# First attention: who copies a tile's output out of PSUM, ScalarE or VectorE

**Trace summary.** One profiled execution on the slowest core, in us unless ns is written; L12 is line 12 of the kernel. 1 busy time (PEld: TensorE's weight loads), 2 busy tenths in 40 slices (PEclk: granted clock), 3 DMA queues, 4 the chain that ended last, 5 costly groups with the idle time before them and its releaser, 6 DMA issues. The chain is left out here.

```text
span 2854.7 us, 68423 instructions
## 1 busy us (share of the span) xinstructions
PE 2664.2 (93%) x24258; PEld 1790.8 (63%) x24258; DVE 2322.4 (81%) x4777; ACT 2152.9 (75%) x3215; POOL 975.9 (34%) x890
## 2 busy tenths in 40 slices
PE   5879999999999999989899999999999969999998
PEld 2343333333333333336589898888888859999997
DVE  6939999998999999986577777777777757999997
ACT  1269999999999999972267776767777756777775
POOL 1300000000000000001135454444445457999987
PEclk9999999999999999999999999999999979999999
DMA  2279301010101030002100000000000017787775
GB/s 108 78 204 329 97 2 31 2 31 2 31 2 31 2 90 2 2 1 74 54 11 24 25 23 25 23 25 23 27 23 27 21 56 228 226 229 221 222 218 133
DMA packets 169627, 212.66 MB, mean 74 GB/s; under 512 B 15984, under 2 KB 153840, under 8 KB 167344
## 3 DMA queue, kind: packets, MB, share of 16 engines
q1 hardware_dynamic: 154944, 190.58, 22.0%
q0 software_dynamic: 14448, 19.14, 3.3%
HBM read 133.49 MB, written 76.19 MB: 73 GB/s over the span
## 5 line engine op out<-in xcount | busy, mean ns | idle before, releaser
L520 ACT ACTIVATE big<-ps,big 128x1024 f32<-128x1024 f32 x1024 | 1049.7, 1263 | 23.3 <-PE ps L618 20.5
L618 PE MATMUL ps<-big 128*32 128x512 f16 x8192 | 578.7, 381 | 59.8 <-ACT big L520 29.8
L618 PEld LDWEIGHTS ps<-big 128*32 128x32 f16 x8192 | 198.3, 96 | 601.7 <-ACT big L520 298.0
L631 PE MATMUL ps<-big 128*32 128x512 f32 x4096 | 528.6, 592 | 0.4 <-ACT big L520 0.4
L1090 POOL TENSOR_TENSOR w_parts<-extra,w_parts 128x512 fp32r<-128x512 f32 x256 | 329.9, 1293 | 437.5 <-ACT w_parts L1322 435.1
L580 DVE TENSOR_TENSOR big<-big 128x1024 f32<-128x1024 f32 x320 | 391.9, 1225 | 72.7 <-ACT big L520 60.5
L582 DVE TENSOR_TENSOR big<-big 128x1024 f32<-128x1024 f32 x320 | 396.4, 1239 | 11.0
L484 POOL COPY big<-big 128x512 f32 (+1 forms) x16 | 22.4, 1401 | 1073.0 <-DVE big L561 1073.0
L1734 POOL TENSOR_TENSOR e_parts<-big,e_parts 128x512 fp32r<-128x512 f32 x228 | 306.7, 1828 | 17.0 <-ACT e_parts L1827 17.0
L1155 PE MATMUL ps<-v_hi,w_parts 128*128 128x256 f32 x1024 | 305.9, 299 | 0.0
L1157 PE MATMUL ps<-v_hi,w_parts 128*128 128x256 f32 x1024 | 290.7, 284 | 0.0
(11 more groups left out here) (207 smaller groups left out, 5864.2 us busy)
## 6 DMA issues: line engine op xcount, KB each, us to landing
big<-w_in SPq DMA_DIRECT2D x78, 1024.0 KB, 7.5
x_slots<-big SPq DMA_DIRECT2D x34, 1040.0 KB, 12.3
big<-qk_scr SPq DMA_DIRECT2D x64, 256.0 KB, 6.4
big<-x_slots SPq DMA_DIRECT2D x39, 260.0 KB, 2.7
qk_scr<-big SPq DMA_DIRECT2D x64, 128.0 KB, 1.9
big<-b_in SPq DMA_DIRECT2D x39, 128.0 KB, 8.0
big<-x_in SPq DMA_DIRECT2D x8, 512.0 KB, 8.4
big<-xT_in SPq DMA_DIRECT2D x4, 1024.0 KB, 12.4
```

Source lines behind the costliest of these rows:

```text
L520: nc.scalar.activation(probs[:, g % RING_P, 2 * (u % 2):2 * (u % 2) + 2, :], ps[:, at:at + 2, :], ACT.Exp, bias=bound[hb]).then_inc(exp_do ...
L618: last = nc.tensor.matmul(ps[32 * j:32 * j + 32, at + a, :], kst[hb][:, P * k + 32 * j:P * k + 32 * j + 32], qst[hb][:, 2048 * half + 512 ...
L631: last = nc.tensor.matmul(ps[32 * j:32 * j + 32, out_bank(t), :], vh[hb][:, 4 * r + j, :], probs[:, g % RING_P, j, :], start=(r == 0), sto ...
```

**Timings so far.**

- median of three runs: 2853.91 us
- profiled execution: time, span: 2856.51 us, 2854.7 us
- PE, DVE, ACT busy, share of the whole span: 93%, 81%, 75%
- 300 to 500 us (first attention): PE, DVE, ACT busy of 200 us: 191.43, 182.86, 195.43 us
- L508, 200 to 1200 us: count, first and last start: 58, 214.2 us, 1185.8 us
- the same as time per tile: (1185.8 - 214.2) / 57: 17.05 us, or 68.2 us per run of four

**Reference program.**

```python
q, k, v = split(w_qkv @ groupnorm(x))           # per head: 4096 x 32
q, k = l2norm(q), l2norm(k)
attn = softmax(temperature * q @ k.T, axis=-1)  # per head: 4096 x 4096
out = attn @ v                                  # per head: 4096 x 32
x = x + w_proj @ out
# then, not touched: a second attention (top 32 of 4096) and a mixture of 8 experts
```

**Patch.** The copy of a tile's output goes from ScalarE to VectorE, as a `tensor_copy` of the same 128 x 512 elements. In VectorE's order it stands between the additions for groups 0 and 2 of the next tile; the last one stands ahead of the last fold. ScalarE's wait condition for a free place of the ring is written with `g - RING_P` in place of `g`; as `RING_P` is 4 and the groups 1 and 5 lie 4 apart, it picks the same groups.

```diff
         @block.scalar
...
-            def copy_out(n, t):
-                act.wait_ge(pv_done, n * NG + (RING_P + GROUPS * (t + 1)))
-                if t == 0:
-                    act.wait_ge(fold_done, n + 1)
-                nc.scalar.activation(outT[:, 512 * t:512 * t + 512], ps[:, out_bank(t), :], ACT.Copy).then_inc(o_copied, 1)
...
-                    if not by_pe(g):
+                    if not by_pe(g - RING_P):
                         act.wait_ge(sum_done, n * NDV + (3 + upto[g - RING_P]))
                     for u in (2 * g, 2 * g + 1):
...
-                        if u % (2 * GROUPS) == 2 * (LAG - 1):
-                            if g >= GROUPS:
-                                copy_out(n, g // GROUPS - 1)
-                            elif not isinstance(n, int) or n > 0:
-                                copy_out(n - 1, TILES - 1)
             runs(act, run)
-            copy_out(RUNS - 1, TILES - 1)
 
         @block.vector
...
+            def copy_out(n, t):
+                dve.wait_ge(pv_done, n * NG + (RING_P + GROUPS * (t + 1)))
+                if t == 0:
+                    dve.wait_ge(fold_done, n + 1)
+                nc.vector.tensor_copy(outT[:, 512 * t:512 * t + 512], ps[:, out_bank(t), :]).then_inc(o_copied, 1)
...
                     for g in range(GROUPS * t, GROUPS * (t + 1)):
+                        if g % GROUPS == 1:
+                            if t > 0:
+                                copy_out(n, t - 1)
+                            elif not first_run:
+                                copy_out(n - 1, TILES - 1)
                         if g % GROUPS == GROUPS - 1:
                             add_pe_sums(n, t, ch)
...
             runs(dve, run)
+            copy_out(RUNS - 1, TILES - 1)
             fold(RUNS - 1)
```

**Effect.** Slower: a run takes 0.79% more time than it did.

The changed kernel takes 2877.12 us (median of four runs, 2876.8 to 2879.79) against 2854.66 us for the kernel before on the same chip: a ratio of 1.0079, 95% interval 1.0061 to 1.0096. It is slower by 22.5 us.

A forecast was written before the change was run, and what follows sets the result against it. VectorE's own work was taken to set a floor of 67.8 us a run; 1.6 us of waits made 69.4, 1.2 over today, 16 x 1.2 = 19 us in all. Forecast 2871 us, range 2848 to 2894 us.

The forecast's parts named there:

- VectorE's own work sets a floor near today's time: First attention: VectorE's work alone needs 67.8 us per run of four copies, against 68.2 now, however fast ScalarE is.
- The sums of group 1 behind the fold would wait some 2 us: First attention, after the fold: TensorE's group 1 sums wait for VectorE's copy until about 749.2, some 2 us.
- VectorE keeps waiting for group 6, about 0.4 us a tile: First attention: scores come later, so VectorE still waits for group 6's exponentials, 0.4 us a tile, 1.6 us a run.
- 69.4 us a run, 1.2 us over today, 19 us in all: First attention: floor 67.8 plus waits 1.6 gives 69.4 us a run; 16 x 1.2 = 19 us in all.
- The strongest way to not slower: First attention: group 6's exponentials always ready, VectorE at its floor, 0.4 us a run below today; kernel 2847 us.
- the tie: First attention: TensorE's group 1 sums wait in every tile for VectorE's late copy, which frees their bank.

**Why the prediction was right, and which terms were off.**

The prediction was 2871 us, slower, in a range of 2848 to 2894 us; the kernel took 2877.12 us against 2854.66 us. Its own sum, 2853.9 us and 19 us, gives 2873 us; no reason is given for the 2 us less.

**The main cause.** The change makes TensorE wait for VectorE. A tile's keys go in eight groups, 0 to 7, and the sums of group 1 on TensorE go to the bank of PSUM (the memory TensorE writes to) that holds the previous tile's output, so they cannot start until it is copied out. VectorE reaches the copy only behind its late addition for group 0. The scores and exponentials that follow come later, VectorE itself waits for the exponentials of group 6, and this sets its next copy: a closed loop of 16.66 us a tile. With the copy moved ahead of the addition for group 0, and nothing else altered, the kernel took 2838.65 us, 38.5 us less than the changed kernel, and VectorE's wait for exponentials at L577, all of it at group 6 in the changed kernel, fell from 40.0 to 2.8 us in 1000 us.

That TensorE has to wait at all is in line with the Trainium skill (PSUM — Partial Sum Buffer, section on PSUM bank collisions), whose rule is to guard PSUM with semaphores by bank and quadrant, or more simply by bank. The kernel keeps to it, and the trace agrees: TensorE's sums start at 757.73, just after the copy's 757.00 to 757.68. What would happen without the guard no run here shows.

**Point by point.**

- *VectorE's own work sets a floor near today's time, so relief for ScalarE brings little.* Right in kind. With the copy ahead of the addition for group 0 VectorE ran almost without waits for ScalarE (2.8 us in 1000) and set the time. The floor was put at 67.8 us a run of four tiles, one of them with the fold, in which the outputs of the run before are turned and divided; with this early copy four tiles with one fold took 67.40 us, and the next four 66.54 us. Two terms made it too high. The copy was taken at its row's 0.69 us, but it costs 0.60 us in VectorE's order (a tile took 16.01 us with the early copy, 15.41 in the kernel before): in the changed kernel the addition behind it starts at 704.11, before the copy begun at 703.51 ends at 704.19. And the fold tile that was read had a slow addition, 1.53 in place of 0.69 us, which occurs behind six of fifteen folds, while GpSimd copies the next head's values. The tile read for the 15.41 us does have a gap of 0.16 us that the trace puts down to an exponential, against the prediction's words; the same gap stands in its neighbours, put down to VectorE's own addition, so the 15.41 us stand.
- *The sums of group 1 behind the fold would wait some 2 us.* Right for the fold it was read from: 1.92 us in the same one after the change. Of fifteen folds in the stage it is 1.77 to 1.92 us behind the six with the slow addition, and 0.93 to 0.94 us behind the nine without it.
- *VectorE keeps waiting for group 6, about 0.4 us a tile.* This is the term that was mis-sized. The mechanism was right, but the wait was 0.69 to 0.70 us in all 58 tiles looked at, 1.2 us more per run of four tiles. The prediction took it as what would be left of today's wait; the trace shows it set by the loop.
- *69.4 us a run, 1.2 us over today, 19 us in all.* Two stretches of four tiles, one behind the other, took 70.15 and 69.17 us, the stage grew by 20.1 us. Floor too high and wait too small nearly cancel, so the sum came out better than its terms, and that part is luck.
- *The strongest way to not slower: the exponentials of group 6 always in time, and 2847 us.* This did not happen with the copy where the change puts it. It is what the earlier copy brings about, and then the time is 2838.65 us.

**That it is not VectorE's load** was shown by putting the same amount of work on VectorE, in the same place, while ScalarE kept the copy: 2856.50 against 2856.71 us. VectorE's waits for exponentials fell from 53.2 to 18.5 us in 1000 us and took up the work. ScalarE's relief is worth something as well, once the tie is gone: 2856.50 us with ScalarE copying, 2838.65 us with VectorE copying early, with nearly the same work on VectorE.

The floor itself is made of additions whose time can be worked out. The Trainium skill (VectorE: DVE Perf Modes, section on the TRN2 errata) gives an fp32 `tensor_tensor` add of N elements (N + 151) / 0.96 ns, an estimate of 1224 ns for 1024 elements. The trace agrees: the first addition of a group took 1223 to 1225 ns in the mean, before and after.

**What to carry to other kernels.**

Before work goes to an engine with spare time, look at who waits for its result and how far that engine lags behind at the place where the work goes: here the spare time took up the work, and the lag cost 42 us in the stage, measured against the early copy. The place in the order counted for more than the length: one addition earlier turned the same copy from a loss of 0.8% into a gain of 0.65%. And where all waits of an engine are equal to the hundredth from tile to tile, look for a closed loop between engines and shorten a part of it.

**What the runs showed that was not expected.**

With the copy moved two additions later, TensorE came back from a wait of 3.35 us at half speed: a granted clock of 0.50 over the next 6 us, the level of 1.2 GHz, and 1.93 us in place of 1.03 for the same eight products. In the tile behind it, after a wait of 3.33 us, the first eight products still took 1.07 us and the eight of the next weighted sum 1.96 us, at a clock of 0.72 over 6.1 us. In the changed kernel, after waits of 1.92 us and less, the clock of the whole stage was 1.00.

The mean length of ScalarE's exponentials is no measure of its pace, since they overlap. It was 1263 ns before and 1141 ns after, though the kernel after is slower; busy time over count was 1.025 us before (964.8 / 941) and 1.028 us after (947.6 / 922).

VectorE's additions lengthened from 1.23 to 1.51 us, and from 0.69 to 1.53 us, while GpSimd was copying from SBUF in the same microseconds. In the changed kernel, behind one fold, and the short addition behind the next:

```profile
751.49 1.22 DVE L577 TENSOR_TENSOR big<-big 128x1024 f32<-128x1024 f32 x1
752.74 1.51 DVE L579 TENSOR_TENSOR big<-big 128x1024 f32<-128x1024 f32 x1
754.29 1.53 DVE L583 TENSOR_TENSOR big<-big 128x512 f32<-128x512 f32 x1
...
824.30 0.69 DVE L583 TENSOR_TENSOR big<-big 128x512 f32<-128x512 f32 x1
```

```profile
751.75 1.44 POOL L484 COPY big<-big 128x512 f32 x1 [67.88 <-DVE big L553]
753.13 1.17 POOL L471 COPY big<-negt 128x1 f32 x1
754.24 1.04 POOL L472 COPY big<-big 128x1024 f32 x1
```

The addition that was already running when GpSimd began kept its 1.22 us, and at 824.30, with no copy by GpSimd beside it, the short one kept its 0.69 us. The Trainium skill (SBUF — State Buffer, section on who interferes with whom) has a VectorE instruction with two SBUF inputs contend with a GpSimd instruction that reads SBUF; the trace agrees, with those two lengths.
